# Graph attention and a mixture of experts: six of the late expert's weight chunks are split inside the expert stage instead of four

**Profile.** The page is one execution under the profiler, slowest core; times in us unless marked ns, Lnnn a source line. Parts: engine busy times, 40 slices in busy tenths (PEclk is TensorE's granted clock), DMA queues, the critical chain, the costliest instruction groups (busy, mean ns, idle before and its releaser), DMA issues.

```text
span 1082.3 us, 38338 instructions
## 1 busy us (share of the span) xinstructions
PE 992.8 (92%) x17326; PEld 826.4 (76%) x17326; DVE 752.2 (70%) x1153; ACT 685.4 (63%) x765; POOL 77.8 (7%) x96
## 2 busy tenths in 40 slices
PE   4897789999998999899979965999999999999996
PEld 2566789999998999899956655677767776777674
DVE  5996799999999999999999976453323332333232
ACT  4897999999998999889838762333322332233221
POOL 5220000000000000000000002121000100110000
PEclk9999999999999999999989976999999999999998
DMA  7684423533344333543146868761000102673700
GB/s 290 239 294 108 160 91 121 188 129 120 120 163 154 119 120 134 183 158 120 42 176 228 271 184 327 286 245 41 21 21 21 41 21 111 241 263 125 314 11 21
DMA packets 49383, 162.88 MB, mean 150 GB/s; under 512 B 14978, under 2 KB 15234, under 8 KB 41284
## 3 DMA queue, kind: packets, MB, share of 16 engines
q1 hardware_dynamic: 43860, 141.80, 36.5%
q0 software_dynamic: 5360, 18.63, 4.8%
HBM read 117.54 MB, written 42.88 MB: 148 GB/s over the span
## 4 chain that ended last, share of the span: by engine, by line
PE 51%; DVE 3%; issue 2%; DMA 1%; ACT 0%; POOL 0%; DVEq 0%; POOLq 0%; ACTq 0%
PE psum L1579 18%; PE psum L1591 17%; PE psum L1523 4%; PE psum L1458 4%; PE psum L1459 2%; PE psum L1471 2%; PE psum L1531 1%; PE psum L1559 1%; PE psum L1504 1%; PE psum L1512 1%; DMA out_dram<-y_sb,to_now 0%; DMA xg<-x_dram,from_now 0%; PE psum L1521 0%; DVE lo_hot L1256 0%; DVE gm L1081 0%
## 5 line engine op out<-in xcount | busy, mean ns | idle before, releaser
L804 ACT ACTIVATE gm<-s1row,steep_bias 128x2048 int8<-128x2048 f32 x200 | 381.8, 1988 | 18.0 <-PE psum L1459 16.0
L1458 PE MATMUL psum<-bda,gm 128*128 128x99 bf16 x4096 | 325.0, 209 | 23.5 <-DVE gm L1081 15.0
L1458 PEld LDWEIGHTS psum<-bda,gm 128*128 128x128 fp8e4 x4096 | 319.4, 97 | 23.4 <-DVE gm L1081 16.9
L1459 PE MATMUL psum<-bdt,gm 128*128 128x66 f16 x3072 | 246.6, 194 | 1.1 <-issue 1.1
L1459 PEld LDWEIGHTS psum<-bdt,gm 128*128 128x128 fp8e4 x3072 | 240.0, 98 | 0.9 <-issue 0.9
L1579 PEld LDWEIGHTS psum<-xgT,wall 128*128 128x128 f16 x3648 | 206.7, 98 | 5.7 <-issue 1.4
L1579 PE MATMUL psum<-xgT,wall 128*128 128x128 f16 x3648 | 208.3, 220 | 1.2 <-DVE wall L1121 1.2
L881 ACT ACTIVATE hid<-psum,b_all 128x128 f32<-128x128 f32 x304 | 86.7, 368 | 191.8 <-PE psum L1579 191.8
L1591 PE MATMUL psum<-wall,hidT 128*128 128x512 f16 x912 | 202.9, 379 | 0.0
L1591 PEld LDWEIGHTS psum<-wall,hidT 128*128 128x128 f16 x912 | 87.7, 98 | 98.9
L1081 DVE TENSOR_TENSOR gm<-gm,adj 128x1024 int32<-128x1024 int32 x96 | 114.6, 1219 | 10.5 <-ACT gm L804 7.6
(11 more groups left out here) (227 smaller groups left out, 1087.8 us busy)
## 6 DMA issues: line engine op xcount, KB each, us to landing
wall<-wsp SPq DMA_DIRECT2D x16, 2048.0 KB, 12.2
stage<-in_L_ffn_w_dram SPq DMA_DIRECT2D x28, 1024.0 KB, 7.5
wsp<-pre_hl SPq DMA_DIRECT2D x40, 512.0 KB, 3.6
adj_in<-in_adj_dram SPq DMA_DIRECT2D x16, 1024.0 KB, 5.1
s1row<-s_dram SPq DMA_DIRECT2D x14, 1024.0 KB, 4.7
wsp<-wall SPq DMA_DIRECT2D x16, 512.0 KB, 7.3
x_in<-in_x_dram SPq DMA_DIRECT2D x16, 256.0 KB, 5.8
px<-in_x_dram SPq DMA_DIRECT2D x16, 256.0 KB, 3.1
```

The source lines that it names most:

```text
L804: act.activation(gm[j], s1row[h % 2][:, :], ACT.Relu, bias=steep_bias[:, j, h:h + 1], scale=STEEP).then_inc(step_ready, 1)
L1458: pe.matmul(sums[:, it, 0:WB], gm[j][:, it * P:(it + 1) * P].bitcast(fp8), src_a[:, j, :], start=False, stop=(j == NT - 1), skip_group_che ...
L1459: ins = pe.matmul(sums[:, it, WB:WB + WD], small[:, it * P:(it + 1) * P].bitcast(fp8), src_t[:, j, :], start=False, stop=(j == NT - 1), sk ...
```

**Old kernel.**

- time, median of 3 runs: 1087.32 us (1086.49 to 1089.72)
- profiled execution, its own time: 1084.0 us
- its span: 1082.3 us
- TensorE matmuls busy: 992.8 us (92%)
- VectorE busy: 752.2 us (70%)
- ScalarE busy: 685.4 us (63%)
- GpSimd busy: 77.8 us (7%)
- mean granted TensorE clock: 0.97

**Task.**

```python
x = x + gat(layernorm(x), adj)                  # 16 heads, W_seq, a1, a2, masked softmax, W_out, elu
h_in = layernorm(x)
logits = (cumsum(h_in, 0) / arange(1, N + 1)[:, None]) @ router_w     # (2048, 4)
probs = softmax(logits); idx = argmax(probs); gate = probs[idx]
for e in range(4):
    h = gelu(h_in @ w1[e] + b1[e])              # w1[e]: 512 x 2048
    y_e = h @ w2[e] + b2[e]                     # w2[e]: 2048 x 512
    y = y + onehot[:, e:e+1] * y_e
x = x + gate * y
```

**Modification.** Six chunks of `LATE` are left for the expert stage instead of four, three in the second pass and three in the third. `PRE`, the number of chunks in the heads, follows from `LATE_CHUNKS` and goes from 20 to 18, so that the heads with two chunks are now the eighth and the sixteenth (before: the fourth, eighth, twelfth and sixteenth). In the second pass the high parts are made behind the groups 1 and 2 and behind `rows_T`, in the third behind the groups 0 and 2 and behind `rows_T`; the low parts of the last two of each pass follow group 3. The count that the reload of `LATE` waits for is computed from `LATE_CHUNKS`.

```diff
-    LATE_CHUNKS = 4
+    LATE_CHUNKS = 6
     PRE = len(EARLY_SPLIT) * CH - LATE_CHUNKS
     PRE_OF = [range(PRE * h // H, PRE * (h + 1) // H) for h in range(H)]
     PRE_AT = (5, 11)
-    LATE_HI = ({}, {1: (0,), 3: (1,)}, {1: (2,), 3: (3,)})
-    LATE_LO = ({}, {2: (0,), 3: (1,)}, {2: (2,), 3: (3,)})
+    LATE_HI = ({}, {1: (0,), 2: (1,), FQ: (2,)}, {0: (3,), 2: (4,), FQ: (5,)})
+    LATE_LO = ({}, {2: (0,), 3: (1, 2)}, {1: (3,), 3: (4, 5)})
```

**Predicted.** ScalarE was taken to bound heads with two chunks, TensorE the expert stage: 1087.3 - 3 (heads) + 10 + 3 (late gates) + 1.5 (clock) = 1099 us, 8 times in 10 between 1092 and 1105.

**Effect.** Run time went up by 1.4%.

| | before | after |
|---|---|---|
| time, median | 1088.52 us (4 runs, 1086.49 to 1090.1) | 1101.24 us (4 runs, 1100.19 to 1105.73) |
| ratio to before | | 1.0137, 95% interval 1.0108 to 1.0165 |
| profiled execution, its span | 1084.0 us, 1082.3 us | 1100.19 us, 1098.5 us |
| TensorE matmuls busy | 992.8 us | 991.9 us |

What follows compares the result with a forecast made beforehand.

Steps and rivals of the forecast that it cites:

- The main cause: Expert stage: a pass's third chunk needs a load issued within that pass, so GpSimd opens the next pass's gate late.
- The size of the standing: Between expert passes: TensorE stands about 10 us until the gate at about 717.3, and about 3 us one pass on.
- The clock: Expert stage, after TensorE's stall: a lower granted clock may add 1.5 us.
- The heads: Two heads lose a chunk each, a 1.9 us ScalarE copy; TensorE's deficit bounds the return, 3 us for both.
- The other side: Load in half of 8.2 us, gate 6 us late, next in time, heads return 6.7 us: 1087 us; within 0.3% 0.08.

**Why the prediction was right, and which terms were off.**

Forecast were 1099 us, within 1092 to 1105, with a chance of 0.86 of slower by over 0.3%; measured were 1101.24 us and, beside the experiments, 1099.15 us, against 1088.52 and 1087.78 us of the kernel before.

- **The main cause, as forecast.** The third late chunk of a pass needs a stage buffer whose load is issued within that pass, and GpSimd, by an increment in its queue, lets TensorE into the next pass only after it has issued that chunk's stores. In the profile after, TensorE stands 8.40 us before the third pass and 3.71 us before the fourth, both ended by that increment in GpSimd's queue. With GpSimd's increment moved ahead of the chunks, and all else as changed, the kernel took 1084.67 us, 14.5 us less than the changed kernel beside it. With the six chunks put two a pass over three passes it took 1082.16 us. So neither the two extra chunks nor the waits of ScalarE and VectorE cost TensorE more than about 1 us; the order in one queue does.
- **The size of the standing.** Forecast: 10 us, worked out as a load of 8.2 us, a copy, a subtraction, two stores and a load in a row, and 3 us for the pass behind it. Measured: 8.40 and 3.71 us, 12.1 in all where 13 were forecast. The chain was the one foreseen, and its load landed 8.15 us after issue. What was too long is the way to that load: it was issued 15.54 us after the second pass began, not 17.12 as in the trace before, and that is the difference of 1.6 us. The Trainium skill ("DMA: Bandwidth & Descriptors", section "Anatomy of one DMA — SWDGE (gpsimd) path") fits a transfer on GpSimd's path with 2.0 us plus its bytes over 436 GB/s, an estimate of 4.4 us for 1 MB. That doesn't price a load as it stands here, behind two stores of 512 KB in the same queue: in the trace the landings took 7.5 to 10.0 us.
- **The clock.** Forecast: 1.5 us for a lower granted clock. Measured: 2.70 us. TensorE stood from 708.05; the granted clock was 0.99 up to 712 us and 0.50, the level of 1.2 GHz, from there, and came back at about 722, so that the first 192 matmuls of the third pass took 13.58 us and not 10.88. Behind the second standing, of 3.71 us, it was 1.00, so that only the first one cost more than itself. That is not a rule: with 20 chunks split in the heads instead of 18, and the same expert stage, a second standing of 3.85 us was followed by a clock of 0.50, and the first matmuls of the fourth pass took 12.52 us. The Trainium skill ("TensorE: Matmul & The Clock Gate", section "What's actually happening") says that a gate halves the array's clock unless recent activity holds it open; the fall in the first standing agrees with it.
- **The heads: right in direction, too small, and not for the reason given.** The step that failed is that ScalarE sets the pace in a head with two chunks, so that TensorE's idle time there bounds what comes back, taken as 3 us for both heads. The two heads that lost a chunk went from 29.65 and 29.63 to 26.08 and 26.09 us. In the first, ScalarE was busy all the time with two chunks and with one, as forecast. In the second it was busy 25.49 of 29.63 us before and 24.59 of 26.09 after, and the head returned as much, while VectorE was busy 28.01 and 25.68 us: there VectorE is the fuller engine. That VectorE sets the pace in these heads is argued from such shares; no run tests it. With two chunks put back into the heads and nothing else changed the same heads took 28.16 and 28.15 us, so that both together return 4.1 to 7.1 us. Across all heads the return is 5.6 us by the medians of the kernel with two a pass and of the kernel before (1082.16 against 1087.78), and 6.4 us by those of the changed kernel with and without the two chunks in the heads (1099.15 against 1105.57), of which about 1 us is the clock behind the second standing, by one trace of each.
- **How the sum held.** 14.5 us of loss and 3 of gain were forecast. In the two passes the trace after shows 14.8 us of loss (12.1 and 2.7). From the end of the last head to the end of the span, the three traces with the increment behind three chunks took 543.65, 544.07 and 544.61 us, where the kernel before took 528.25 and the one with two a pass 527.75: 15 to 17 us of loss. The medians say 14.5 to 17.0 (the changed kernel against the one with the increment first, and against the one with two a pass). The gain is 5 to 6 us. Both are somewhat larger than forecast, and that most of the difference cancels in the total is luck.
- **The other side.** It was said that the time would come out even if the load landed in half of 8.2 us, the next pass began in time and each lighter head returned 3.35 us. The last of these came about in the profiled executions (3.5 us a head), though not against the trace with the heavier heads put back (2.1 us); the first did not, as no load of these chunks landed in under 7.4 us in any trace.

What stays open is why the heads, by the same instructions, took 404.15 us in one execution and 412.15 in another. In the longer one the eighth and the eleventh head took 30.75 and 31.57 us at a mean granted clock of 0.89 and 0.95, and in the shorter one 28.15 and 27.59 us at 1.00; but the fourteenth took 29.66 against 26.71 us at 1.00 in both, so the clock is at most a part of it. Open is also why the clock fell behind a second standing of 3.85 us in one trace and not behind 3.71 and 3.68 us in two others.

**What to carry to other kernels.**

An increment that releases the busiest engine should not stand in a queue behind work that has to wait for something else: moved ahead of three late chunks, it was worth 14.5 us, and the work behind it then hid although its own waits had grown. Work hidden under passes stayed hidden where each piece had 13 to 15 us between the issue of its load and its use: two buffers carried two pieces a pass with no wait of TensorE, and three a pass, with the increment in front, with one wait of 1.0 us. And a stage whose length differs by 8 us between executions can't be judged from one trace of each kernel: the two traces put the return of the lighter heads at 0.1 us, the medians of many runs at 5 to 6.

**What the runs showed of the hardware that was not expected.**

- The standing of 8.40 us cost 11.1 us, as the clock stayed at half speed for about 5 us after TensorE had begun again (716.45 to about 722); that of 3.71 us cost nothing beyond itself. With two chunks put back into the heads, standings of 8.35 and 3.85 us cost 10.5 and 5.5 us, as the clock fell behind the second too.
- A head came back to the same length in one trace after another, and then did not: the fourth and the twelfth took 26.08 to 26.10 us with one chunk in all four traces, but with two 28.16 and 28.15 us in one trace and 29.65 and 29.63 in another. From the trace before to the one after, heads elsewhere were up to 2.3 us longer (29.83 for 27.52 us), and VectorE waited for TensorE's sums in 21 places instead of 10. That the lighter heads hand their gain on in this way is not shown, as VectorE waited in 17 places, 11.0 us in all, in the trace with the heavier heads too.
